# A decoder layer: where eight blocks of FFN weights are decoded, and the key bias times Wq in fp32

### What is the reference?

```python
x = layernorm(x + attention(x, w_qkv, w_o))        # x (8, 256, 1024), 32 heads, 8 kv heads, rope, causal
Q = x @ Wq.T + bq;  K = ctx @ Wk.T + bk            # ctx (8, 256, 1024)
x = layernorm(x + softmax(Q @ K.T / 32) @ ctx)
# FFN weight: 4 bit planes give an index, one of 16 levels a row
for p in range(4):
    bits = (qweight[p][:, :, None] >> shifts & 1).reshape(O, 1024)
    idx = idx | bits << p
w = take_along_axis(lut4, idx, axis=1)             # (1024, 1024); the branch with 8 bits is not reached
x = layernorm(x + x @ w.T + bias)
```

### What does the change do?

EARLY goes from 6 to 5: three blocks (5, 6, 7) are decoded in the fold, in single steps between the splits, and the last of them is turned behind the fold's last product. In QKV the turn of a block comes two slots after its last step in place of one, the split of the next input goes ahead of the block's split, and the second half of the last values has a tile of its own. The copy of the row that is bk times Wk's columns goes from VectorE to ScalarE. The other bias row, bias times Wq, was made from a two-column weight (high and low part of the bias) in fp32r; now it is made in fp32 with a weight of 32 columns of which one is not zero, in four column groups of the array, and the sum over the groups is taken by the matmul that spreads the row, which moves to m = 3. The spread of the first row moves into m = 7.

```diff
-EARLY = 6
+EARLY = 5
...
-        b_hl = const("b_hl", [P, 2, KT, 2], F32R)
+        b_hl = const("b_hl", [P, KT, 2], F32R)
+        b_wide = const("b_wide", [P, KT, HD])
...
+        def v_tile(g, j):
+
+            return early_v[:, :, :] if (g, j) == (GROUPS - 1, 1) else v_st[:, :, :]
...
-        PARTS_OF = {(g, c): ((1, 1, 1, 1, 1, 1), (1, 1, 2, 1, 1, 1), (1, 1, 1, 1, 1, 1), (1, 1, 1, 1, 1, 0))[g][c] for g, c in ORDER}
+        PARTS_OF = {(g, c): ((1, 1, 1, 1, 1, 1), (1, 2, 1, 1, 1, 1), (1, 2, 1, 1, 1, 1), (0, 0, 0, 0, 0, 0))[g][c] for g, c in ORDER}
...
-        F_TURN = {ORDER[i + 1]: b for b, i in DECODED_AT.items()}
+        F_TURN = {ORDER[i + 2]: b for b, i in DECODED_AT.items()}
...
-        LATE_PARTS = {1: 1, 2: 2, 3: 2, 4: 2, 5: 1}
-        F_FOLD, LATE_FBANK = {4: BATCH - 2, 6: BATCH - 1}, (bank[7], bank[4])
+        F_FOLD = {1: (BATCH - 3, (bank[7], bank[4])), 4: (BATCH - 2, (bank[7], bank[4])), KT - 1: (BATCH - 1, (bank[0], bank[1]))}
...
+                if m in (2, 4):
+                    b = EARLY + m // 2
+                    sp.wait_ge(codes_ready, 2 * b)
+                    load_planes(b)
+                if m in (3, 5):
+                    b = EARLY + m // 2
+                    sp.wait_ge(pick_step, PICKS * b)
+                    load_lut(b)
+                if m in (4, 7):
+                    store_f(BATCH - 3 + m // 5)
...
+            def spread_u():
+
+                pe.wait_ge(urow_ready, KT)
+                pe.wait_ge(f_lo_ready, 2 * (BATCH - 1))
+                for half in range(2):
+                    nc.tensor.matmul(WBANK[half][:, :], ones[0:2, :], b_rows[0:2, 0, half * BANK:(half + 1) * BANK],
+                                     start=True, stop=True).then_inc(b_spread, 1)
+
             def fold(m, slot):
 
                 pe.wait_ge(wk_lo_ready, m + 1)
                 for half in range(2):
+                    if m == KT - 1 and half == 1:
+                        spread_u()
...
             for half, o in enumerate((bank[7], bank[4])):
                 for dt in range(KT):
                     cols = slice(half * BANK, (half + 1) * BANK)
-                    nc.tensor.matmul(o[0:2, :], b_hl[:, 1, dt, :], wq_hi[:, dt, cols], start=dt == 0, stop=False)
-                    mm = nc.tensor.matmul(o[0:2, :], b_hl[:, 1, dt, :], wq_lo[:, dt, cols], start=False, stop=dt == KT - 1)
+                    row = o[HD * (dt % 4):HD * (dt % 4 + 1), :]
+                    nc.tensor.matmul(row, b_wide[:, dt, :], wq_hi[:, dt, cols].bitcast(F32), start=dt < 4, stop=False,
+                                     skip_group_check=True)
+                    mm = nc.tensor.matmul(row, b_wide[:, dt, :], wq_lo[:, dt, cols].bitcast(F32), start=False,
+                                          stop=dt >= KT - 4, skip_group_check=True)
                 mm.then_inc(bA_done, 1)
             u_row(1, 1)
             fold(1, 1)
+            pe.wait_ge(bA_ready, 2)
+            turn_f(*F_FOLD[1])
             for m in range(2, KT):
                 u_row(m, m % 2)
                 fold(m, m % 2)
-                if m in F_FOLD:
-                    turn_f(F_FOLD[m], LATE_FBANK)
-            pe.wait_ge(f_lo_ready, 2 * BATCH)
-
-            pe.wait_ge(bA_ready, 2)
-            pe.wait_ge(urow_ready, KT)
-            pe.wait_ge(cD_ready, 1)
-            for it in range(KT):
-                mm = nc.tensor.matmul(OBANK[:, it:it + 1], b_rows[0:2, 1, it * P:(it + 1) * P], ones[0:2, 0:1], start=True,
-                                      stop=True)
-            mm.then_inc(b_spread, 1)
-            for half in range(2):
-                nc.tensor.matmul(WBANK[half][:, :], ones[0:2, :], b_rows[0:2, 0, half * BANK:(half + 1) * BANK], start=True,
-                                 stop=True).then_inc(b_spread, 1)
+                if m == 4:
+                    turn_f(*F_FOLD[m])
+                if m == 3:
+                    pe.wait_ge(cD_ready, 1)
+                    for it in range(KT):
+                        mm = nc.tensor.matmul(OBANK[:, it:it + 1], b_rows[:, 1, it * P:(it + 1) * P], ones[:, 0:1],
+                                              start=True, stop=True)
+                    mm.then_inc(b_spread, 1)
+            pe.wait_ge(m_lo_ready, 2 * (KT - 1))
+            turn_f(*F_FOLD[KT - 1])
...
+            pe.wait_ge(f_lo_ready, 2 * (BATCH - 1))
+            keys(ACC[0][:, :], 0, cT_lo_ready)
             pe.wait_ge(m_lo_ready, 2 * KT)
             pe.wait_ge(ubc_ready, 2)
             pe.wait_ge(bA_ready, 3)
-            keys(ACC[0][:, :], 0, cT_lo_ready)
...
-            def values_out(g):
+            def values_out(g, j):
 
                 act.wait_ge(x_used, KT * (g + 1))
-                for j in range(2):
-                    wait(act, v_stored, 16 * (2 * g + j))
-                    copy(v_st[:, :, :].rearrange("p t c -> p (t c)"), VBANK[j][:, :]).then_inc(v_copied, 1)
+                wait(act, v_stored, 16 * (2 * g + j if g < GROUPS - 1 else 2 * g))
+                if (g, j) == (GROUPS - 1, 1):
+                    act.wait_ge(pick_step, PICKS * EARLY)
+                copy(v_tile(g, j).rearrange("p t c -> p (t c)"), VBANK[j][:, :]).then_inc(v_copied, 1)
 
             for kt in range(KT):
...
                     w_high(c + 3)
                 if (g, c) in F_TURN:
                     f_high(F_TURN[g, c])
+                if c == PAIRS:
+                    values_out(g, 1)
...
-            for m in range(KT):
+            for m in range(KT - 1):
                 if m == KT - 2:
-                    act.wait_ge(pick_step, PICKS * BATCH)
-                m_high(m, m % 2)
+                    act.wait_ge(fps_ready, 2 * (BATCH - 1))
+                for half in range(2):
+                    m_high(m, m % 2, half)
+                if m == 0:
+                    u_row(0)
+                if m in F_FOLD:
+                    f_high(*F_FOLD[m])
+                u_row(m + 1)
                 if m < KT - 2:
                     wk_high(m + 2, m % 2, m // 2 + 2)
-                if m in F_FOLD:
-                    f_high(F_FOLD[m], LATE_FBANK)
+            act.wait_ge(pick_step, PICKS * BATCH)
+            for half in range(2):
+                act.wait_ge(b_spread, half + 3)
+                copy(u_bc[:, half * BANK:(half + 1) * BANK], WBANK[half][:, :]).then_inc(ubc_ready, 1)
 
             def ctx_high(g, kt, src):
                 if kt == 0:
                     act.wait_ge(cT_ld, 16 * KT * (g + 1))
                 copy(cT_hi[:, kt, :], src[:, kt, :]).then_inc(cT_hi_ready, 1)
 
...
+            act.wait_ge(m_done, 2 * KT)
+            for kt in range(5):
                 ctx_high(0, kt, cT_first)
-            act.wait_ge(f_stored, 32 * BATCH)
-            for half in range(2):
-                act.wait_ge(b_spread, half + 3)
-                copy(u_bc[:, half * BANK:(half + 1) * BANK], WBANK[half][:, :]).then_inc(ubc_ready, 1)
+            act.wait_ge(fps_ready, 2 * BATCH)
+            m_high(KT - 1, 1, 0)
+            for kt in range(5, KT):
+                ctx_high(0, kt, cT_first)
+            m_high(KT - 1, 1, 1)
+            f_high(*F_FOLD[KT - 1])
 
...
-                return [[spread(0, 32)], tree[0:5], tree[5:10], tree[10:15]]
+                return [[spread(s, s + 8) for s in range(0, 32, 8)], tree[0:5], tree[5:10], tree[10:15]]
...
-                if (g, c) in F_TURN:
-                    f_low(F_TURN[g, c])
                 if c == PAIRS and g < GROUPS - 1:
                     for kt in range(KT):
                         x_low(g + 1, kt)
+                if (g, c) in F_TURN:
+                    f_low(F_TURN[g, c])
...
+            late_steps = [go for b in range(EARLY, BATCH) for part in decode(b) for go in part]
+
+            def decode_late(first, n):
+                for go in late_steps[first:first + n]:
+                    go()
+            decode_late(0, 5)
+            m_low(0, 0, 0)
+            decode_late(5, 5)
+            m_low(0, 0, 1)
+            decode_late(10, 5)
             for half, o in enumerate((bank[7], bank[4])):
                 dve.wait_ge(bA_done, half + 1)
-                nc.vector.tensor_copy(b_rows[0:2, 1, half * BANK:(half + 1) * BANK], o[0:2, :]).then_inc(bA_ready, 1)
-            u_row(1)
+                nc.vector.tensor_copy(b_rows[:, 1, half * BANK:(half + 1) * BANK], o[:, :]).then_inc(bA_ready, 1)
+            decode_late(15, 3)
             wk_low(2, 0)
-            m_low(1, 1)
-            wk_low(3, 1)
-            late_parts = [part for b in range(EARLY, BATCH) for part in decode(b)]
-
-            def decode_late(m):
-                first = sum(LATE_PARTS.get(i, 0) for i in range(m))
-                for part in late_parts[first:first + LATE_PARTS.get(m, 0)]:
-                    for go in part:
-                        go()
-            decode_late(1)
-            for m in range(2, KT):
-                u_row(m)
-                m_low(m, m % 2)
-                if m < KT - 2:
-                    wk_low(m + 2, m % 2)
```

(117 more changed lines are left out.)

### What did one profiled run look like?

The page is one execution under the profiler, slowest core; times in us unless marked ns, Lnnn a source line. Parts: engine busy times, 40 slices in busy tenths (PEclk is TensorE's granted clock), DMA queues, the critical chain, the costliest instruction groups (busy, mean ns, idle before and its releaser), DMA issues.

```text
span 1351.2 us, 24764 instructions
## 1 busy us (share of the span) xinstructions
PE 1283.4 (95%) x7990; PEld 1046.4 (77%) x7990; DVE 904.9 (67%) x2504; ACT 529.5 (39%) x1579; POOL 476.1 (35%) x403
## 2 busy tenths in 40 slices
PE   8899699996799999999999988999999999999998
PEld 6688588885577777777777766788888888788886
DVE  7987778876878878888884286336353535556655
ACT  4220202117877777777772111234342423200000
POOL 3511121224555565556561000043535351222221
PEclk9999899997799999999999988899999999999999
DMA  7254515339734444444334113204233246422221
GB/s 267 96 174 141 172 67 186 113 121 265 208 103 126 122 137 121 127 130 118 125 108 156 32 34 125 94 20 146 85 129 121 80 170 251 154 94 93 86 78 69
DMA packets 132568, 170.40 MB, mean 126 GB/s; under 512 B 36368, under 2 KB 94736, under 8 KB 131856
## 3 DMA queue, kind: packets, MB, share of 16 engines
q1 hardware_dynamic: 132496, 169.47, 38.4%
HBM read 112.80 MB, written 56.62 MB: 125 GB/s over the span
## 4 chain that ended last, share of the span: by engine, by line
PE 71%; issue 12%; DVE 8%; POOL 4%; DMA 3%; SPq 2%; ACT 1%; POOLq 0%; DVEq 0%; ACTq 0%
PE bank L763 13%; PE bank L615 12%; PE bank L617 12%; PE bank L616 12%; PE bank L707 7%; PE bank L692 4%; POOL x2b L1811 3%; PE bank L664 3%; PE bank L734 2%; PE bank L738 2%; DVE pick L1362 1%; PE bank L870 1%; DVE pick L1351 1%; DVE bits L1323 1%; DMA vv<-v_scr 1%
## 5 line engine op out<-in xcount | busy, mean ns | idle before, releaser
L1739 POOL TENSOR_TENSOR prob<-prob,rinv 128x512 f32<-128x512 f32 x192 | 204.8, 1067 | 177.9 <-DVE rinv L1412 177.6
L1070 ACT ACTIVATE prob<-bank,nmax 128x256 f32<-128x256 f32 (+1 forms) x512 | 211.4, 427 | 90.2 <-DVE nmax L1404 82.9
L1404 DVE CUSTOM_DVE_ANT_0 bank<-bank,mask 128x256 f32<-128x256 f32 (+1 forms) x512 | 168.8, 381 | 6.0 <-PE bank L692 3.3
L615 PE MATMUL bank<-xc_hi,w_hi 128*128 128x512 f32 x320 | 126.6, 396 | 16.2 <-DVE xc_lo L1271 16.2
L707 PE MATMUL bank<-ident,prob 128*128 128x128 f32 x768 | 127.5, 291 | 4.5 <-POOL prob L1739 4.1
L616 PE MATMUL bank<-xc_lo,w_hi 128*128 128x512 f32 x320 | 125.7, 393 | 0.0
L617 PE MATMUL bank<-xc_hi,w_lo 128*128 128x512 f32 x320 | 125.7, 393 | 0.0
L692 PE MATMUL bank<-k,q 96*128 96x256 f32 (+1 forms) x512 | 106.8, 313 | 14.2 <-ACT prob L1070 7.7
L707 PEld LDWEIGHTS bank<-ident,prob 128*128 128x128 f32 x768 | 88.7, 145 | 39.5 <-issue 18.1
L1070 ACT ACTIVATION_READ_ACCUMULATOR prob<-bank,nmax 128x1 f32 x512 | 108.1, 211 | 0.0
L763 PE MATMUL bank<-wo_hi,att_hi 128*128 128x512 f32 x256 | 104.5, 408 | 0.0
(11 more groups left out here) (176 smaller groups left out, 3075.7 us busy)
## 6 DMA issues: line engine op xcount, KB each, us to landing
q<-qk_scr SPq DMA_DIRECT2D x192, 128.0 KB, 2.4
qk_scr<-rot SPq DMA_DIRECT2D x80, 256.0 KB, 2.5
x_st<-x_scr SPq DMA_DIRECT2D x32, 512.0 KB, 3.9
xc_in<-x_cols SPq DMA_DIRECT2D x32, 256.0 KB, 4.3
y<-x SPq DMA_DIRECT2D x16, 512.0 KB, 3.7
x_scr<-y SPq DMA_DIRECT2D x16, 512.0 KB, 2.7
cx_in<-ctx_in SPq DMA_DIRECT2D x16, 512.0 KB, 4.9
x_scr<-x_st SPq DMA_DIRECT2D x16, 512.0 KB, 3.0
```

Of the source, the lines that this page charges most:

```text
L615: nc.tensor.matmul(o, l_hi, r_hi, start=first, stop=False)
L1070: mm = nc.scalar.activation(prob[:, k % 4, i * keys:(i + 1) * keys], SBANK[pos][:, i * keys:(i + 1) * keys], ACT.Exp, bias=nmax[:, k % 4, ...
L1404: mm = nc.vector.tensor_tensor_reduce(part, part, mask[:, 2 * P - keys:2 * P], 1.0, BIGGEST, ALU.add, ALU.min, nmax[:, k % 4, i:i + 1])
L1739: nc.gpsimd.tensor_tensor(pr, pr, rinv[:, k % 4, 0:n].unsqueeze(2).to_broadcast([P, n, keys]), ALU.mult)\
```

### How long did it take before?

| | |
|---|---|
| measured, median of 3 | 1352.1 us (1351.19 to 1353.31) |
| profiled execution, its own time | 1352.97 us |
| its span | 1351.2 us |
| TensorE busy | 1283.4 us (95%) |
| VectorE busy | 904.9 us (67%) |
| ScalarE busy | 529.5 us (39%) |
| GpSimd busy | 476.1 us (35%) |
| mean granted TensorE clock | 0.971 |

### What happened to the run time?

Faster: a run takes 1.8% less time than it did.

The changed kernel takes 1328.17 us (median of 4 runs, 1326.62 to 1330.24) against 1352.7 us before (median of 4 runs, 1351.19 to 1353.68): 24.5 us less, ratio 0.9821, 95% interval 0.9802 to 0.9839. Its profiled execution has a span of 1327.5 us, with TensorE busy 1278.4 us at a mean granted clock of 0.982 (before 1283.4 us at 0.971).

What follows compares the result with a forecast made beforehand. The prediction took TensorE (95% busy) as the bound, so only its stops and the half clock after them count. Its terms, 17 + 3 + 17 - 1 - 2 - 2 = 32 us, gave 1320 us, range 1308 to 1335.

Steps and rivals of the forecast that it cites:

- the fold: Fold: waits for the bias row copy, half clock and the fold's end give back about 17 us, before small costs.
- QKV: QKV: later block turns behind the input split shorten TensorE's stops; with some clock kept, about 17 us.
- the start of the attention: Behind QKV: the 7.5 us wait for the first exponent loses the last block's decode; loads stay, so 3 us gained.
- 2 and 3 us were to be left: QKV group boundaries: the 7.2 us stop shrinks to about 2, the 13.4 us near 150 to about 3.
- a turn: Fold: one more turn of a decoded block costs 1 us.
- the bias product: Fold: in fp32 with four column groups it takes 7 to 10 us, 2 us more than before.
- small matmuls: Mid-fold: together with the late store of the last block they may cost 2 us.
- the last store: Late store of the last block: together with small matmuls in mid-fold it may cost 2 us.
- VectorE's extra block: Fold: the third block adds about 20 us of VectorE work, which fits, tightly.
- the copy's move to ScalarE: Fold: bias row copy leaves VectorE, against TensorE's 10.4 us wait; part of the fold's about 17 us.
- the short steps: Fold: VectorE's decode is cut into short steps in place of whole parts; part of the fold's about 17 us.
- The way to slower: Column groups do not overlap (+18 us), VectorE's queue stalls the fold, last store holds cross attention: near 1358 us; slower 0.04.

### Why was the prediction right, and which of its steps were not?

**The main cause.** The kernel gets faster by 24.5 us (1352.7 to 1328.2) because work that TensorE waits for no longer stands behind long stretches of decode in VectorE's list. This frees the fold: from its first product to the first of the cross attention it takes 109.9 us in place of 126.1, though a third block is decoded in it. 10.4 us of these are TensorE's waits for a copied bias row, which are gone; the rest goes with the half clock behind them and the shorter way into the cross attention, which now starts at full clock (granted clock 1.00 from 836 to 843 us, where the kernel before had 0.52 from 859 to 866). The same cause shortens the stops at the group boundaries of QKV: with the old order put back in QKV alone the changed kernel took 1338.2 us, 10.0 us more. About 8 us of the gain are lost again in the attention, where the diff changes no work: VectorE's loop there now starts at another place of its instruction list, and put back to the old place it gave the kernel 1321.2 us. The prediction named 1320 us with a range that holds the measured time, and the direction. Its terms were all off: QKV (17 us expected, 8.6 found) and the attention (nothing expected, 8 lost) came out worse, the start of the attention (3 expected, 5 to 7 found) and the fold (12 expected, 17.5 found) better. That these errors partly cancelled is luck.

**QKV: 17 us were expected, its last product comes 8.6 us earlier.** The step that failed is what would be left of two stops of TensorE. At the first group boundary it had waited 7.2 us for a decoded block, at the second 13.4 us for a block and for the split of the next input; 2 and 3 us were to be left, and 6.0 and 5.5 us were. With the transposing of the decoded block out of the way, TensorE reaches the end of a group before the next input is there. The chain of waits of the changed kernel at the first boundary:

```profile
69.77 0.70 DVE rot L1344
...
70.61 1.30 POOL rot L1767
71.90 1.26 POOL rot L1768
73.18 0.33 SPq L398
...
75.02 4.03 DMA xc_in<-x_cols
79.07 0.64 ACT xc_hi L1027
79.73 0.70 DVE xc_lo L1313
...
80.57 0.76 PE bank L626
81.34 0.43 PE bank L627
```

The loads of the next input stand in the DMA list behind the store of a rope pair, that store waits for GpSimd's split, and that for VectorE. They leave as late as before the change: at 75.02 and 149.47 us, in the kernel before at 74.17 and 149.38. What VectorE did ahead of that rope pair, from its timeline:

```profile
63.84 1.53 DVE L1396 TENSOR_SCALAR pick<-bits,lut_x,lut 128x1024 int32<-128x1024 int32 x2
65.47 4.42 DVE L1407 COPY_PREDICATED pick<-bits,pick 128x1024 int32<-128x1024 int32 x3
69.77 0.69 DVE L1344 TENSOR_TENSOR rot<-bank,tab 128x512 f32<-128x512 f32 x1
```

The first two rows are a part of a decode, 5.9 us long, and TensorE had begun its last product of the pair at 61.77 us. So at this boundary the wait that is left has the same root as the old ones, a stretch of decode ahead of what others wait for; a run with shorter stretches in QKV was not made. The prediction took the old wait away and did not ask what TensorE would wait for next. The products behind it also start at half clock (granted clock 0.50 from 80 to 84 us; 0.43 us apart, 0.23 from 84.65 on).

**The start of the attention: 3 us were expected, 6.6 came at the first exponent.** It is ahead by 15.2 us where QKV's end is ahead by 8.6. Before, VectorE's split of the last block stood ahead of the first maximum, and ahead of that split ScalarE held the second half of the values, which waited 4.1 us for the store of the first; the changed kernel has a tile for it. ScalarE before, and below it in the changed kernel:

```profile
305.79 0.60 ACT L1002 ACTIVATE v_st<-bank 128x512 f32<-128x512 f32 x1 [4.11 <-DMA v_scr<-v_st]
309.09 0.47 ACT L1070 ACTIVATE prob<-bank,nmax 128x256 f32<-128x256 f32 x1 [1.72 <-DVE nmax L1404]
```

```profile
292.97 0.59 ACT L1027 ACTIVATE early_v<-bank 128x512 f32<-128x512 f32 x1
293.93 0.47 ACT L1098 ACTIVATE prob<-bank,nmax 128x256 f32<-128x256 f32 x1 [0.36 <-DVE nmax L1449]
```

The prediction named the block, but not the store. Some of this lead is gone by the first layernorm statistics, 14.0 us ahead.

**The attention: nothing was expected, 8 us were lost.** This term was missing. VectorE's loop over the batches starts at another place of its instruction list, 949 in place of 1008. At the jump back VectorE then stands 2.0 us (seen at 444.7 us), and a batch with a jump takes 51.4 to 51.9 us in place of 50.0. With 59 tiny memsets ahead of the loop (each clears one column), which put it back to 1008, the changed kernel took 1321.2 us and a batch 50.0 us. With 197 ahead of the loop of the old kernel, at 1205, that one took 1364.5 us in its one run in place of 1353.5, of which some 4 us are spent ahead of the attention, and its instruction queue moved 57 packets in place of 31. That the place of the loop is the cause is shown; how the chip comes to it is not. The Trainium skill (Runtime: NRT & Kernel Launch, Instruction fetch mechanics) says that most engines hold two blocks of 256 instructions, and that a taken branch whose target is outside them waits for a fetch. The stall at the jump, the 25 packets more and the same loss at 949 and at 1205, which is 256 further, agree with this; a loop of 291 instructions touches two blocks or three, as it happens to start. Where the blocks begin no trace here shows.

**The fold: 12 us were expected in all (17 less 1 for a turn and 4 for the bias product, small matmuls and the last store), 17.5 came.** The mechanism was right and the costs were set too high. The bias product in fp32, in four column groups, took 7.0 us where the one before took 7.4 (748.2 to 755.6 us). The small matmuls in mid-fold did not lower the clock, which was 1.00 from 780 to 840 us. The store of the last block held nothing. The spread of the first row took 1.9 us at full clock where it had taken 3.25 us at the fold's end, mostly at half clock. VectorE's extra block fitted: 84.8 us busy of the 113 from 730 to 843, with TensorE busy 112.4. What the new bias product and the moved spreads give by themselves was not run.

**Which part freed the fold.** The prediction named both the copy's move to ScalarE and the short steps. The move alone, in the kernel before, shortened the fold by 9.8 of the 16.2 us (the whole kernel took 1345.8 us); then TensorE waited 4.0 us for the long decode itself. In the changed kernel the copies put back on VectorE between the short steps cost nothing (1327.2 us). So what counts is the length of what stands ahead of the copy, and with short steps the move is not needed. The short steps alone in the old kernel were not run.

**The way to slower** named three conditions, and none was met: column groups that do not overlap, a VectorE that stalls the fold, and a last store that holds the cross attention.

### What carries over to other kernels?

When a wait is taken off the critical engine, follow the releaser of the wait behind it (here the next input's load, held by a store in the same DMA list, and that by a part of a decode) before booking the whole wait as gain. Work that others wait for goes between short pieces of filler work; here it then did not matter which of two engines did it. When time is lost in a loop that the diff does not touch, compare its period and the instruction queue's packets with those of before; a few cheap instructions ahead of the loop tell whether its place is the cause.

### What was not expected of the hardware?

- A loop of 291 VectorE instructions took 50.0 us a turn or 51.4 to 51.9 us, only by where it starts in the instruction list (1008 against 949 or 1205), with 31 against 56 or 57 packets on the instruction queue. The profile puts the 2.0 us down to an engine that had long been done.
- The 64 fp32 passes with weights of 32 columns in four column groups took 7.0 us although four passes of one group always follow each other in the program. The order of issue did not cost the overlap.
